# Attention masks added on TensorE in eight tiles of 64x32 instead of two products of 32 rows

## The diff under test

In all tiles but the first of a level, the two mask products (32 rows by 128 columns of the array, one for each bank) become eight (64 rows by 32 columns), four for each bank, each with the 512 moving columns of its bank. The picking matrix is then a piece of the identity, whose lower 32 rows are zeros, and the 64 rows of the mask repeat it twice. A nop of TensorE stands ahead of them. The first tile of a level stays as it was.

```diff
-                    for b in range(2):
-                        out = ps[0][:, b * CH:b * CH + CH].rearrange("p (h n) -> p h n", n=P)
-                        if first:
-                            r, pick = slice(0, P), g.identb[:, :]
-                        else:
-                            r = slice(b * WIN, b * WIN + WIN)
-                            pick = g.identw[r, :]
-                        m = mask[r, 1 if first else 0, :].rearrange("p (a n) -> p a n", a=1)
-                        nc.tensor.matmul(out, pick, m.to_broadcast([r.stop - r.start, 4, P]),
-                                         start=True, stop=False, skip_group_check=True)
+                    if first:
+                        for b in range(2):
+                            nc.tensor.matmul(ps[0][:, b * CH:b * CH + CH].rearrange("p (h n) -> p h n", n=P),
+                                             g.identb[:, :],
+                                             mask[:, 1, :].rearrange("p (a n) -> p a n", a=1).to_broadcast([P, 4, P]),
+                                             start=True, stop=False, skip_group_check=True)
+                    else:
+                        pe.nop(nofuse=True)
+                        for at in range(0, P, WIN):
+                            for b in range(2):
+                                r = slice(64 * b, 64 * b + 64)
+                                m = mask[r, 0, :].rearrange("p (a n) -> p a n", a=1)
+                                nc.tensor.matmul(
+                                    ps[0][at:at + WIN, b * CH:b * CH + CH].rearrange("p (h n) -> p h n", n=P),
+                                    g.identb[r, r.start:r.start + WIN], m.to_broadcast([64, 4, P]),
+                                    start=True, stop=False, skip_group_check=True)
```

## The computation

```python
for i in range(DEPTH):                      # DEPTH = 6, two stacks
    x = attn_layer(shift_tokens(x), Wqkv[i], q_scale[i], k_scale[i], Wo[i]) + x
    x = ffn_layer(shift_tokens(x), ln_g[i], ln_b[i], W1[i], b1[i], W2[i], b2[i]) + x

# in attn_layer: 16 heads of 64, windows of w = 32 queries that see
# the keys of the window before and of their own
mask = (it < jb) | (it > jb + w) | (jb == -1)
sim = jnp.einsum('bhwie,bhwje->bhwij', bq, bk2) * QK_SCALE
sim = jnp.where(mask, -jnp.finfo(sim.dtype).max, sim)
attn = jax.nn.softmax(sim, -1)
out = jnp.einsum('bhwij,bhwje->bhwie', attn, bv2)
```

## Where the time went without the edit

| what | value |
|---|---|
| median of 3 runs | 4035.14 us (4033.5 to 4038.83) |
| the profiled execution's own time | 4035.92 us |
| its span in the trace | 4034.1 us |
| TensorE products busy | 3752.8 us, 93% of the span |
| TensorE weight loads busy | 2600.4 us, 64% |
| VectorE busy | 3379.0 us, 84% |
| ScalarE busy | 2693.9 us, 67% |
| GpSimd busy | 2109.7 us, 52% |

### Profiler output for the unedited kernel

The page is one execution under the profiler, slowest core; times in us unless marked ns, Lnnn a source line. Parts: engine busy times, 40 slices in busy tenths (PEclk is TensorE's granted clock), DMA queues, the critical chain, the costliest instruction groups (busy, mean ns, idle before and its releaser), DMA issues. The chain is left out here.

```text
span 4034.1 us, 153265 instructions
## 1 busy us (share of the span) xinstructions
PE 3752.8 (93%) x67080; PEld 2600.4 (64%) x67080; DVE 3379.0 (84%) x4657; ACT 2693.9 (67%) x3661; POOL 2109.7 (52%) x1195
## 2 busy tenths in 40 slices
PE   6899999999999999976888979999999999999997
PEld 4577777777777777752333347777777777777775
DVE  4789889898888888947888668988988989888885
ACT  1577777777776777722777737777767777777774
POOL 1666666666666666620000036666666666666662
PEclk7999999999999999976999989999999999999998
DMA  2211211111111111101110022111111121111110
GB/s 63 87 42 36 60 40 42 57 36 55 47 36 53 41 37 38 35 21 53 33 33 31 20 77 70 35 52 45 39 54 41 37 64 35 53 47 36 38 36 27
DMA packets 96297, 179.71 MB, mean 45 GB/s; under 512 B 19708, under 2 KB 62200, under 8 KB 93944
## 3 DMA queue, kind: packets, MB, share of 16 engines
q1 hardware_dynamic: 93784, 172.53, 14.1%
q10 hardware_dynamic: 2080, 0.79, 0.1%
HBM read 54.38 MB, written 4.26 MB: 15 GB/s over the span
## 5 line engine op out<-in xcount | busy, mean ns | idle before, releaser
L1085 POOL TENSOR_TENSOR f_kn<-f_rot,f_ny 128x1024 f32<-128x1024 f32 x192 | 466.8, 2432 | 564.9 <-DVE f_ny L944 564.9
L1074 POOL TENSOR_TENSOR f_prob<-f_prob,f_sinv 128x1024 f32<-128x1024 f32 x192 | 365.3, 1902 | 507.6 <-DVE f_sinv L901 507.4
L1078 POOL TENSOR_TENSOR f_rot<-f_rot 128x1024 f32<-128x1024 f32 x192 | 455.8, 2374 | 110.6 <-DVE f_rot L855 108.1
L847 DVE TENSOR_TENSOR f_rot<-f_ps,f_tab 128x1024 f32<-128x1024 f32 x384 | 467.7, 1218 | 36.0 <-PE f_ps L474 22.9
L855 DVE TENSOR_TENSOR f_rot<-f_ps,f_tab 128x1024 f32<-128x1024 f32 x384 | 467.5, 1217 | 2.9
L1590 ACT ACTIVATE ca_pt<-ca_ps 128x256 f32<-128x256 f32 (+3 forms) x928 | 326.9, 426 | 197.5 <-PE ca_ps L1615 126.6
L1080 POOL TENSOR_TENSOR f_rot<-f_rot 128x1024 f32<-128x1024 f32 x192 | 455.1, 2370 | 5.7 <-DVE f_rot L855 1.2
L1754 DVE TENSOR_REDUCE ca_mpart<-ca_ps 128x1 f32<-128x512 f32 (+3 forms) x640 | 350.1, 603 | 83.2 <-PE ca_ps L1615 42.0
L474 PE MATMUL f_ps<-f_w_qkv,f_xst 128*128 128x512 f32 x768 | 367.6, 601 | 24.6 <-DMA f_xst<-za 13.0
L528 PE MATMUL f_ps<-f_oT,f_w_o 128*128 128x128 f32 x3072 | 381.6, 277 | 7.4 <-ACT f_gel L783 2.3
L528 PEld LDWEIGHTS f_ps<-f_oT,f_w_o 128*128 128x128 f32 x3072 | 358.8, 192 | 26.0 <-issue 26.0
(11 more groups left out here) (174 smaller groups left out, 8227.3 us busy)
## 6 DMA issues: line engine op xcount, KB each, us to landing
f_vB<-f_vA SPq DMA_DIRECT2D x192, 384.0 KB, 3.6
f_vB<-f_vA SPq DMA_DIRECT2D x192, 128.0 KB, 3.4
f_w_qkv<-in_Wqkv SPq DMA_DIRECT2D x12, 1536.0 KB, 8.3
f_xst<-za SPq DMA_DIRECT2D x192, 64.0 KB, 1.8
f_w_o<-in_Wo SPq DMA_DIRECT2D x12, 512.0 KB, 5.6
f_w<-in_W SPq DMA_DIRECT2D x12, 341.0 KB
f_rope<-in_rope SPq DMA_DIRECT2D x2, 1536.0 KB, 12.0
parts_scratch<-ca_part SPq DMA_DIRECT2D x6, 512.0 KB, 2.6
```

The source lines that it names most:

```text
L847: nc.vector.tensor_tensor(rot1[:, x, :].rearrange("p (h d) -> p h d", d=DH), src, cos.to_broadcast([P, HEADS, DH]), ALU.mult)
L1074: nc.gpsimd.tensor_tensor(heads(prob[:, e, :]), heads(prob[:, e, :]), each_head(sinv[:, :]), ALU.mult).then_inc(a_done, 1)
L1078: nc.gpsimd.tensor_tensor(rot1[:, 0, :], rot1[:, 0, :], rot2[:, 0, :], ALU.add).then_inc(q_add, 1)
L1085: nc.gpsimd.tensor_tensor(heads(kn[:, e, :]), heads(rot1[:, 1, :]), each_head(ny[:, HEADS:2 * HEADS]), ALU.mult).then_inc(k_n, 1)
```

## On the chip

New time over old: 1.0238, so slower.

The kernel takes 4130.06 us (median of 5 runs, 4129.84 to 4134.53) against 4035.14 us: 1.0238 times the time before (95% interval 1.0225 to 1.025), 95 us slower.

What follows compares the result with a forecast made beforehand. The prediction took TensorE to bound the kernel in the two stacks. Saving 0.05 to 0.09 us in each of 180 tiles, 9 to 16 us off 4035.14 us, it forecast 4021 us, with a range of 4006 to 4040 us.

Steps and rivals of the forecast that it cites:

- The step on the mask products: Mask step on TensorE: eight products side by side in the scores' tiling, 0.23 to 0.27 us instead of 0.32 in a tile.
- multiply this by 180 tiles: Whole kernel: 0.05 to 0.09 us saved in each of 180 changed tiles on TensorE's path, 9 to 16 us.
- nothing else is near: In the two stacks no other engine is close to TensorE as the bound; VectorE is 84% busy.
- a little: Mask step: time for the nop and six further loads on top of some 0.21 us, in all 0.23 to 0.27.
- The way to the other side: Mask step: long streams run only four abreast, 0.43 us instead of 0.32, 20 us more, 4055 us; slower had chance 0.17.

## Review

### Why the prediction was wrong

**The main cause is the nop, not the mask products.** The prediction had 9 to 16 us saved, 4021 us; the kernel became 95 us slower. With the nop alone put ahead of the old two products it took 4109.45 us against 4037.07 us, 72 us more. With the new eight products and a small product in place of the nop it took 4059.97 us, 23 us over. That the two add up to 95 us is in part chance: the small product makes each pair of tiles some 0.14 us longer, about 13 us of the 23 if all 96 pairs pay it, an estimate.

**How the nop costs that.** Of the eight pairs of tiles of a level, four are unrolled and four run in a loop. The code of the unrolled ones and of the loop's first round is fetched while it runs (fetched pairs); the later rounds need no fetch (looped pairs). The fetched code comes by DMA in 16 KB blocks, about one for 258 records. The scores push 256 instructions through in 1.4 us, while two blocks never start less than 3.2 us apart in the traces of before, of after and of the nop alone, so a block must be asked for well ahead of the scores. Before the change the wait for the copied keys sat on the first mask product; with the nop, the nop waits for them, and its record ends 0.08 us after their copy. With the nop alone, and every instruction in its old place, the scores of 29 tiles stop at a block's border. The packet of code ahead of the stop starts a median of 1.13 us after the copy of the keys and never less than 1.00 us after it; before the change the same packets started a median of 0.45 us ahead of the end of the copy. So the nop keeps TensorE's sequencer from going on until the keys are there, and the next block comes that much later. In the trace of after there are 37 such stops, 78 us from the record ahead of each to the one behind it, and in all of them TensorE resumes 2.3 to 3.0 us after the start of the last code packet. The moment of the request itself is not in the trace; that it follows the nop's release is read from the packets.

**The step on the mask products was right in kind and close in size.** The prediction said the eight would run side by side in the scores' tiling, 0.23 to 0.27 us with nop and loads instead of 0.32 us, and 0.05 to 0.09 us saved in a tile. They take 0.22 us, and looped pairs, which fetch no code, went from 33.32 to 33.16 us, 0.08 us in a tile. Eight products of 128 columns in the old tiling still took 0.33 us, so the saving comes with the 64x32 tiling and not with the number of products. The Trainium skill, "TensorEngine Tiling (Array Packing)", section "Key Properties", says that a change of the tiling mode drains TensorE; with one change fewer the step is 0.10 us shorter, which agrees, though no run changed the tiling alone.

**The step that failed was to multiply this by 180 tiles and to write that nothing else is near.** The saving shows in looped pairs alone. The nop was priced as "a little" of array time, and it cost 72 us. What it does to how far the sequencer runs ahead, and to the code that must come in time, was no term of the sum. The sign was in the profile before: pairs whose code was fetched took 33.98 us and looped ones 33.32 us with the same work, and the waits had issue stops of up to 1.7 us in the scores and 20.5 us in the attention products. So the supply of code had little slack to give.

**The way to the other side was the wrong one.** The prediction's slower case was long streams running only four abreast, 0.43 us for the step and 4055 us. The step took 0.22 us. The slower outcome, which had a chance of 0.17, came by another way.

**The longer code is the smaller part.** Eight mask products in the old tiling, with no nop, took 4055.49 us against 4036.7 us: about 19 us for 12 more instructions at the scores. The same number far from the scores, with the query and key products cut into more pieces, cost about 6 us. Both also shift the borders of the blocks against the scores, and what that alone does wasn't tried. And with the nop and the new products kept but 12 score instructions left out, the kernel still took 4095.9 us.

**Part of it passes through the clock.** The mean granted clock went from 0.971 to 0.965. After a stop of 2.24 us in the scores that ends at 3565.26 us, TensorE runs at 1.2 GHz, and the value product takes 3.76 us where it takes 1.88 at 2.4 GHz. First the granted clock of the stretch (0.51, third number from the end), then the timeline, with the same product at 1037.64 us for comparison:

```profile
3565.20:3572.00 6.80, 6.74 (x97) 4.03 (x99) 4.01 (x5) 0.40 (x3) 3.17 (x2) 0.51 0.01 2
```

```profile
1037.64 1.88 PE L617 MATMUL f_ps<-f_w_qkv,f_xst 128*128 128x512 f32 x4
...
3565.26 0.67 PE L560 MATMUL f_ps<-f_kT,f_qT 64*32 64x64 f32 x29 [2.24 <-issue]
...
3566.74 3.76 PE L617 MATMUL f_ps<-f_w_qkv,f_xst 128*128 128x512 f32 x4
```

An upper bound of this part is 0.035 x 4128 less 0.029 x 4034, about 27 us. The nop alone brings some of it too: within the stacks its trace has nine stretches at 1.2 GHz, 37 us in all and each next to a stop in the scores, where the trace before has three with 10 us. At half the clock that is at most some 14 of the 72 us, an estimate; its runs were granted a median of 0.969, those of before 0.972. So most of the nop's cost is the issue stops in the scores themselves, which grew from 5.6 to 48.5 us. How the rest of the 95 us divides between clock and longer code stays open, and so does in part why the new products with their nop in the looped pairs alone still gave 4054.79 us.

### What to carry to other kernels

Before a dense stretch of short TensorE instructions in unrolled code, count the code as well as the array. Here blocks of 16 KB never came less than 3.2 us apart, and a nop that waits for late data held back the code and cost 72 us, more than the 58 us that the whole old mask step took in 180 tiles (0.32 us each). Let a product carry the last wait where that is possible, and compare unrolled with looped rounds of the same work; a difference can be a sign that the code comes late. A saving of 0.1 us in the array was kept here only where the code was already on chip.

### What the runs showed of the hardware

- One nop in each of 180 tiles cost 72 us, 0.4 us each on average, but only 0.09 us in a looped pair (33.32 to 33.41 us); most of the rest is in pairs whose code is fetched (33.98 to 35.19 us).
- With the nop alone, the code packets ahead of the 29 stops started 1.00 to 1.69 us after the copy of the keys; the same packets before the change started a median of 0.45 us ahead of the copy's end.
- In the 37 stops after the change, TensorE resumed 2.3 to 3.0 us after a code packet started, though the packet itself took about 1.0 us (median).
- A loop body of 1323 to 1347 TensorE instructions ran its later rounds with no code packet on queue 8, and was 0.7 us a pair faster than the pairs with fetched code, before the change. The Trainium skill, "Runtime: NRT & Kernel Launch", section "Instruction fetch mechanics", names a fetch that a taken branch can force as one reason to unroll fully where possible; here the looped rounds are the faster ones.
- Eight bf16 streams of 512 columns in the eight 64x32 tiles ran side by side: 0.22 us to the scores behind them, where one such stream is 0.213 us at 2.4 GHz.
